# Moving two small products on TensorE: W_v of the first group behind its gate, W_k of the second behind its u

## The chip, the cores and the metric

The kernel runs on all 8 cores of one Trainium2 chip. Each core computes one batch row of 1024 tokens by itself; there is no exchange between cores. The metric is the device time in microseconds of the slowest core.

## The reference

A block of width D = 256 with two branches on one layer norm, added to the input:

```python
xn = layernorm(x)                                   # no weight, no bias
# branch 1: gated linear recurrence, H = 384
gate = xn @ Wg.T;  u = xn @ Wi.T
y     = causal_conv4(u) + conv_b                    # per channel, 4 taps
ig    = sigmoid(y @ lru_Wi.T + bi); rg = sigmoid(y @ lru_Wg.T + bg)
alpha = exp(-8 * softplus(lam) * rg); beta = sqrt(1 - alpha**2 + 1e-6)
h_t   = alpha_t * h_(t-1) + beta_t * ig_t * y_t     # over the 1024 tokens
out1  = (gelu(gate) * h) @ Wo.T
# branch 2: token-shifted feed forward, width 256
xr, xk = mu * xn + (1 - mu) * xn_previous_token
out2  = sigmoid(xr @ W_r) * (relu(xk @ W_k)**2 @ W_v)
result = x + out1 + out2
```

## The kernel before

All tiles hold channels on the 128 partitions and tokens along the free dimension. The 1024 tokens of a core are two groups, A and B, of 512. D is 2 blocks of 128 channels (KD), H is 3 (KH). Every product of branch 1 (Wi, Wg, lru_Wi, lru_Wg, Wo) is made from high and low halves: weight and operand are each split into a rounded part and a remainder, and three of the four part products are summed, so a product with K input blocks takes 3 K matmuls of 512 columns for each output block. The products of branch 2 (W_k, W_r, W_v) are plain fp32, 4 matmuls each; the trace counts each of these twice.

Each engine runs one hand-written order; the engines meet only at semaphores. Nothing is planned at run time: what stands first in an engine's list holds all behind it.

- TensorE (lines 503 to 525): warm-up matmuls, the transposes of A, u of A, W_k of A, W_r of A, gate of A, input gate of A, the transposes of B, recurrence gate of A, u of B, W_v of A, gate of B, recurrence gate of B, input gate of B, W_k of B, W_r of B, W_v of B, Wo of A, Wo of B.
- ScalarE (lines 619 to 677) takes the products out of PSUM: copies, Tanh, Exp, Gelu, Sqrt, each with its table loaded ahead. square_k (575) is a ReLU out of PSUM and a square in SBUF. For B it stands behind the square roots of B (`beta`, line 670).
- VectorE (lines 797 to 899) does the layer norm, the splits, the convolution taps, the scans and the last additions. receptance_times_v (778) multiplies W_v's result by the receptance in place in PSUM; Wo's product is then summed onto it there (`onto`, 481), and finish (784) adds the residual.
- GpSimd computes a few small constants and the reciprocal standard deviation of B.
- SP issues all loads and stores (lines 270 to 300), each behind a wait for a product that tells it when it may start.

PSUM has 8 banks in three tiles: psA and psB of three, psC of two. The tables on lines 95 to 102 say which product of which group uses which tile. W_v of A stays in psC from its product until Wo of A is done, and W_v of B in psB.

Of the kernel before, what the change touches and what calls it, by code (L numbers as in the profile page):

```python
# [5 lines left out]
ALU = mybir.AluOpType  # L6
# [5 lines left out]
P = 128  # L12
# [5 lines left out]
A, B = 0, 1  # L18
# [40 lines left out]
def hawk_rwkv_block(nc: bass.Bass, x: bass.AP, x_t: bass.AP, weights: bass.AP, params: bass.AP, out_t: bass.AP, D, H):  # L59
# [20 lines left out]
    with ExitStack() as ctx:  # L80
# [3 lines left out]
        def sem(name):  # L84
            return ctx.enter_context(nc.semaphore(name))
# [9 lines left out]
        xt_psum = [psC, psB, psC]  # L95
        u_psum = [psA, psB]
        gate_psum = [psA, psA]
        k_psum = [psC, psB]
        r_psum = [psB, psA]
        ig_psum = [psB, psA]  # L100
        rg_psum = [psA, psB]
        v_psum = [psC[:, :, :], psB[:, 0:KD, :]]


        w_hi = sb("w_hi", [P, STOTAL], F32R)
# [71 lines left out]
        def weight(tile, name, k, a, b):  # L177
            n = WCOL[name][2]
            at = SCOL[name] + k * n
            return tile[:, at + a:at + b]  # L180
# [70 lines left out]
        zB_ready = sems("zB_ready", KH)  # L251
        v_ready = sem("v_ready")
        rv_ready = sem("rv_ready")
        oA_ready = sem("oA_ready")
        outA_ready = sem("outA_ready")
        out_stored = sem("out_stored")
# [5 lines left out]
        @block.sync  # L262
        def _(sp_eng):
            def load_weight(name):
                sp_eng.dma_start(raw[name], stored(name)).then_inc(w_loaded[name], 16)

            def load_x(g, n):
                sp_eng.dma_start(x_in[g][:, half_tiles[n], :], x_halves[2 * g + n]).then_inc(x_loaded[g][n], 16)

            load_x(A, 0)  # L270
            load_x(A, 1)
            load_weight("Wi")
            sp_eng.dma_start(par[:, :], params).then_inc(p_loaded, 16)
            load_weight("W_k")
            load_weight("Wg")
            sp_eng.wait_ge(u_ready[0], 1)
            load_weight("W_r")
            sp_eng.wait_ge(xr_ready, 1)
            load_weight("lru_Wi")
            sp_eng.wait_ge(k_ready, 1)  # L280
            load_weight("lru_Wg")
            sp_eng.wait_ge(r_ready, 1)
            load_x(B, 0)
            load_x(B, 1)
            sp_eng.wait_ge(gate_ready, 1)
            load_weight("W_v")
            sp_eng.wait_ge(ig_ready[0], 1)
            load_weight("Wo")

            for g in range(GROUPS):  # L290
                sp_eng.wait_ge(xn_ready, (g + 1) * TT)
                sp_eng.dma_start(x_res[g], xt_groups[g]).then_inc(xres_loaded[g], 16)

            for c in range(KD):
                sp_eng.wait_ge(outA_ready, c + 1)
                sp_eng.dma_start(out_groups[A][:, c, :], acc[A][:, c, :]).then_inc(out_stored, 16)
            for n, (c, t) in enumerate(end_parts):
                sp_eng.wait_ge(outB_ready, n + 1)
                sp_eng.dma_start(out_groups[B][:, c, t], acc[B][:, c, t]).then_inc(out_stored, 16)
            sp_eng.wait_ge(out_stored, 16 * (KD + len(end_parts)))  # L300

        @block.tensor
        def _(pe):
# [35 lines left out]
                    last.then_inc(xt_ready, 1)  # L339

            def transpose_B():
                pe.wait_ge(k_taken, 1)
                for j in range(TT):
                    pe.wait_ge(xn_ready, TT + j + 1)
                    for k in range(KD):
                        last = nc.tensor.transpose(xt_psum[2][:, k, j * P:(j + 1) * P], xn[:, j, k * P:(k + 1) * P],  # L346
                                                   ident[:, :])
                last.then_inc(xt_ready, 1)
# [43 lines left out]
            def project_k(g):  # L392
                if g == A:
                    pe.wait_ge(w_loaded["W_k"], 16)
                    pe.wait_ge(xt_taken, 1)
                else:
                    pe.wait_ge(rg_taken[0], 2)
                    pe.wait_ge(rg_taken[1], 2)
                pe.wait_ge(xk_ready, g + 1)
                for c in range(KD):  # L400
                    last = full_product(k_psum[g][:, c, :], "W_k", c, xk)
                last.then_inc(k_ready, 1)

            def project_r(g):
                if g == A:
                    pe.wait_ge(w_loaded["W_r"], 16)
                    pe.wait_ge(xt_taken, XT_A)
                else:
                    pe.wait_ge(ig_taken[0], 2)
                    pe.wait_ge(ig_taken[1], 2)  # L410
                pe.wait_ge(xr_ready, g + 1)
                for c in range(KD):
                    last = full_product(r_psum[g][:, c, :], "W_r", c, xr)
                last.then_inc(r_ready, 1)
# [51 lines left out]
            def project_v(g):  # L466
                if g == A:
                    pe.wait_ge(w_loaded["W_v"], 16)
                    pe.wait_ge(xt_taken, XT_B)
                else:  # L470
                    pe.wait_ge(k_taken, 2)
                pe.wait_ge(ksq_ready, g + 1)
                for c in range(KD):
                    last = full_product(v_psum[g][:, c, :], "W_v", c, ksq)
                last.then_inc(v_ready, 1)

            def project_out(g, ready):

                K = WCOL["Wo"][1]

                def onto(c, tile, rhs, k, stop=False):
                    return nc.tensor.matmul(v_psum[g][:, c, :], weight(tile, "Wo", k, c * P, (c + 1) * P),  # L482
                                            rhs[g][:, k, :], start=False, stop=stop, skip_group_check=True)

                pe.wait_ge(rv_ready, g + 1)
                if g == A:
                    pe.wait_ge(w_lo_ready["Wo"], 1)
                    pe.wait_ge(z_hi_ready, 1)
                for c in range(KD):
                    for k in range(K):  # L490
                        if g == B and c == 0:
                            pe.wait_ge(zB_hi_ready[k], 1)
                        onto(c, w_hi, z_hi, k)
                        onto(c, w_lo, z_hi, k)
                    if g == A and c == 0:
                        pe.wait_ge(z_lo_ready, 1)
                    for k in range(K):
                        if g == B and c == 0:
                            pe.wait_ge(zB_lo_ready[k], 1)
                        e = onto(c, w_hi, z_lo, k, stop=(k == K - 1))  # L500
                    e.then_inc(ready, 1)
# [8 lines left out]
            project_k(A)  # L510
            project_r(A)
            project_gate(A)
            input_gate(A)
            transpose_B()
            recurrence_gate(A)
            project_u_B()
            project_v(A)
            project_gate(B)
            recurrence_gate(B)
            input_gate(B)  # L520
            project_k(B)
            project_r(B)
            project_v(B)
            project_out(A, oA_ready)
# [3 lines left out]
        def _(act):  # L528
# [121 lines left out]
                decay(A, c)  # L650
            for c in range(KH):
                take_u(B, c)
            square_alpha(A)
            preload_table(ACT.Sqrt, 4)
            beta(A, slice(0, KH)).then_inc(beta_ready, 1)
# [12 lines left out]
            preload_table(ACT.Sqrt, 7)  # L668
            for c in range(KH):
                beta(B, slice(c, c + 1)).then_inc(betaB_ready[c], 1)  # L670
            square_k(B)
            preload_table(ACT.Exp, 8)
            tanh_receptance(B)
            act.wait_ge(ig_ready[KH - 1], 2)
# [5 lines left out]
        def _(dve):  # L680
# [97 lines left out]
            def receptance_times_v(g):  # L778
                dve.wait_ge(r_taken, g + 1)
                dve.wait_ge(v_ready, g + 1)  # L780
                V.scalar_tensor_tensor(out=v_psum[g], in0=acc[g][:, :, :], scalar=1.0, in1=v_psum[g],
                                       op0=ALU.add, op1=ALU.mult).then_inc(rv_ready, 1)

            def finish(g, c, t, ready):

                V.scalar_tensor_tensor(out=acc[g][:, c, t], in0=v_psum[g][:, c, t], scalar=0.5,
                                       in1=x_res[g][:, c, t], op0=ALU.mult, op1=ALU.add).then_inc(ready, 1)

            def softplus_begin():

# [40 lines left out]
            for c in range(KH):  # L831
                low(A, c)
            split_weight("lru_Wg")
            statistics(2, B, every)
            variance(2, every)
            dve.wait_ge(var_ready, 3)
# [19 lines left out]
            low(B, 2)  # L856
            dve.wait_ge(beta_ready, 1)
            V.tensor_tensor(hb[A][:, :, :], hb[A][:, :, :], a2[A][:, :, :], ALU.mult).then_inc(xb_ready, 1)
            receptance_times_v(A)
            dve.wait_ge(xb_ready, 1)  # L860
            for c in range(KH):
                e = V.tensor_tensor_scan(hb[A][:, c, :], alpha[A][:, c, :], hb[A][:, c, :], 0.0, ALU.mult, ALU.add)
# [6 lines left out]
            dve.wait_ge(z_hi_ready, 1)  # L869
            V.tensor_tensor(z_lo[A][:, :, :], z[A][:, :, :], z_hi[A][:, :, :].bitcast(F32), ALU.subtract  # L870
                            ).then_inc(z_lo_ready, 1)
            for c in range(KH):
                dve.wait_ge(betaB_ready[c], 1)
                V.tensor_tensor(a2[B][:, c, :], a2[B][:, c, :], y[:, c, :], ALU.mult).then_inc(by_ready[c], 1)  # L874
# [13 lines left out]
            for c in range(KH):  # L888
                dve.wait_ge(zB_hi_ready[c], 1)
                V.tensor_tensor(z_lo[B][:, c, :], z[B][:, c, :], z_hi[B][:, c, :].bitcast(F32), ALU.subtract  # L890
                                ).then_inc(zB_lo_ready[c], 1)
            dve.wait_ge(xres_loaded[A], 16)
            for c in range(KD):
                dve.wait_ge(oA_ready, c + 1)
                finish(A, c, slice(0, T), outA_ready)
# [87 lines left out]
```

## Time and profile before

| | us |
|---|---|
| time, median of 3 runs | 87.2 (87.13 to 87.82) |
| the profiled execution's own time | 87.81 |
| its span on the slowest core (0) | 86.0 (all cores 85.0 to 86.0) |
| TensorE matmul busy | 80.1 (93%) |
| VectorE busy | 68.6 (80%) |
| ScalarE busy | 59.4 (69%) |
| GpSimd busy | 13.0 (15%) |

Busy time is the union of an engine's instructions in the span of 86.0 us. Matmuls are pipelined, and their ends are modelled, so one matmul is listed longer than the step from one to the next. The time of an execution is longer than its span by what lies around it, here 1.81 us.

### The profile page before, as it was taken

To read this page: it belongs to the slowest core of one execution; us is meant where nothing else is said; L and a number is where in the kernel's file an instruction comes from. 1 tells how busy PE (TensorE), PEld (TensorE's weight loads), DVE (VectorE), ACT (ScalarE), POOL (GpSimd) and SP (SyncE) were. 2 spreads that over 40 slices of the span, in tenths; PEclk is the share of its full clock that TensorE was granted. 3 is DMA by queue.
4 is the path that set the end of the run, shared out by engine and by line. 5 is a ranking of instruction groups with operands and counts; after the bars stand their busy time and mean duration, and the time that the engine had idled before them with its cause. 6 is when DMAs were issued, how large, how long until landed. Compare 5 with 4: busy or idle time off the path is not lost.

```text
span 86.0 us, 965 instructions; the slowest of 8 cores (85.0 to 86.0 us)
## 1 busy us (share of the span) xinstructions
PE 80.1 (93%) x326; PEld 58.8 (68%) x326; DVE 68.6 (80%) x115; ACT 59.4 (69%) x81; POOL 13.0 (15%) x29
## 2 busy tenths in 40 slices
PE   2988999999999998999999999999999999999940
PEld 2978998443878866888864778888874444588820
DVE  0077899999999949699579999999940799899830
ACT  6014896989799464997999997559979998034000
POOL 3000000079888840000000000000000000000000
PEclk9999999999999999999999999999999999999998
DMA  0997000677643056910000000000000000000373
GB/s 14 270 212 232 10 0 0 135 227 205 172 187 96 26 23 216 391 44 0 0 0 0 0 8 0 0 0 0 0 0 0 0 0 0 0 0 0 127 239 122
DMA packets 3140, 6.36 MB, mean 74 GB/s; under 512 B 448, under 2 KB 704, under 8 KB 3136
## 3 DMA queue, kind: packets, MB, share of 16 engines
q1 hardware_dynamic: 3136, 6.31, 26.0%
q8 instruction: 2, 0.03, 0.1%
q14 instruction: 2, 0.02, 0.1%
HBM read 5.26 MB, written 1.05 MB: 73 GB/s over the span
## 4 chain that ended last, share of the span: by engine, by line
PE 58%; POOL 13%; DVE 13%; DMA 4%; issue 4%; ACT 2%; POOLq 1%; DVEq 0%
PE psA L305 23%; PE psB L305 20%; POOL sp L918 5%; PE psC L482 5%; PE psB L482 5%; POOL sp L917 4%; DMA x_in<-x 4%; PE psC L305 4%; DVE stats L693 2%; DVE xk L737 2%; DVE xr L737 2%; PE psC L346 2%; DVE xt_lo L721 1%; DVE xr L730 1%; POOL sp L920 1%
## 5 line engine op out<-in xcount | busy, mean ns | idle before, releaser
L756 DVE SCALAR_TENSOR_TENSOR y<-u,par,y 128x512 f32<-128x512 f32 x18 | 12.7, 746 | 1.6 <-ACT y L564 1.5
L617 ACT ACT_TABLE_LOAD x9 | 11.5, 1283 | 0.9 <-PEq L975 0.7
L305 PE MATMUL psB<-ident 128*128 128x128 f32 x28 | 6.6, 427 | 1.5 <-POOL minus_half L929 1.5
L305 PE MATMUL psA<-xt_hi,w_hi 128*128 128x256 f32 (+1 forms) x24 | 7.2, 369 | 0.0
L305 PEld LDWEIGHTS psB<-ident 128*128 128x128 f32 x28 | 6.2, 332 | 1.5 <-POOL minus_half L929 1.5
L305 PE MATMUL psA<-y_hi,w_hi 128*128 128x512 f32 x18 | 7.1, 394 | 0.0
L305 PE MATMUL psA<-y_hi,w_lo 128*128 128x512 f32 x18 | 7.0, 390 | 0.0
L305 PE MATMUL psA<-xt_hi,w_lo 128*128 128x256 f32 (+1 forms) x24 | 6.4, 334 | 0.0
L693 DVE BATCH_NORM_STATS2 stats<-x_in 128x6 f32<-128x256 f32 x8 | 2.9, 414 | 3.5 <-DMA x_in<-x 3.5
L305 PE MATMUL psA<-xt_lo,w_hi 128*128 128x256 f32 (+1 forms) x24 | 5.5, 336 | 0.0
L305 PE MATMUL psA<-y_lo,w_hi 128*128 128x512 f32 x18 | 5.1, 390 | 0.0
L602 ACT ACTIVATE alpha<-a,half_c 128x512 f32<-128x512 f32 x6 | 4.9, 818 | 0.2
L874 DVE TENSOR_TENSOR a<-a,y 128x512 f32<-128x512 f32 x3 | 1.9, 692 | 3.8 <-ACT a L612 3.8
L305 PEld LDWEIGHTS psA<-xt_hi,w_hi 128*128 128x128 f32 x24 | 4.0, 199 | 1.3 <-DVE w_lo L715 0.6
L305 PE MATMUL psB<-y_hi,w_hi 128*128 128x512 f32 x18 | 4.8, 391 | 0.0
L305 PE MATMUL psB<-y_hi,w_lo 128*128 128x512 f32 x18 | 4.8, 391 | 0.0
L918 POOL TENSOR_TENSOR sp<-sp 128x3 f32<-128x3 f32 x6 | 4.5, 752 | 0.5
L677 ACT ACTIVATE y_hi<-z 128x512 fp32r<-128x512 f32 x3 | 1.8, 633 | 3.8 <-DVE z L887 3.8
L305 PE MATMUL psB<-y_lo,w_hi 128*128 128x512 f32 x18 | 4.4, 389 | 0.0
L305 PEld LDWEIGHTS psA<-xt_hi,w_lo 128*128 128x128 f32 x24 | 3.8, 188 | 0.7 <-issue 0.2
L536 ACT ACTIVATE std<-mean_var,eps_bias 128x2 f32<-128x2 f32 x2 | 0.6, 296 | 5.2 <-DVE mean_var L699 5.2
L305 PEld LDWEIGHTS psA<-xt_lo,w_hi 128*128 128x128 f32 x24 | 3.8, 188 | 0.5
(125 smaller groups left out, 193.1 us busy)
## 6 DMA issues: line engine op xcount, KB each, us to landing
x_in<-x SPq DMA_DIRECT2D x4, 256.0 KB, 3.2
x_in<-x_t SPq DMA_DIRECT2D x2, 512.0 KB, 4.9
z<-weights SPq DMA_DIRECT2D x2, 384.0 KB, 6.0
w_full<-weights SPq DMA_DIRECT2D x3, 256.0 KB, 2.7
out_t<-acc SPq DMA_DIRECT2D x3, 256.0 KB, 2.4
a<-weights SPq DMA_DIRECT2D x1, 576.0 KB, 4.6
hb<-weights SPq DMA_DIRECT2D x1, 576.0 KB, 4.8
w_full<-weights SPq DMA_DIRECT2D x1, 384.0 KB, 3.9
```

Source lines behind the costliest of these rows:

```text
L305: return nc.tensor.matmul(dst, lhs, rhs, start=start, stop=stop)
L346: last = nc.tensor.transpose(xt_psum[2][:, k, j * P:(j + 1) * P], xn[:, j, k * P:(k + 1) * P], ident[:, :])
L482: return nc.tensor.matmul(v_psum[g][:, c, :], weight(tile, "Wo", k, c * P, (c + 1) * P), rhs[g][:, k, :], start=False, stop=stop, skip_gro ...
L602: nc.scalar.activation(alpha[g][:, c, :], a2[g][:, c, :], ACT.Exp, scale=half_c[:, c:c + 1], bias=half_c[:, c:c + 1]).then_inc(alpha_ready, 1)
L617: nc.scalar.activation(table_probe[:, 1 + n:2 + n], table_probe[:, 0:1], function)
L677: nc.scalar.activation(z_hi[B][:, c, :], z[B][:, c, :], ACT.Copy).then_inc(zB_hi_ready[c], 1)
L693: e = V.bn_stats(stats[:, j, :], x_in[g][:, j, :])
L737: e = V.scalar_tensor_tensor(out=dst[:, k, :], in0=xr[:, k, :], scalar=pcol(mu, k), in1=xt[:, k, before], op0=ALU.mult, op1=ALU.add)
L756: V.scalar_tensor_tensor(out=y[:, c, :], in0=u[:, c, at:at + T], scalar=pcol("conv_w", c * TAPS + n), in1=y[:, c, :], op0=ALU.mult, op1=AL ...
L874: V.tensor_tensor(a2[B][:, c, :], a2[B][:, c, :], y[:, c, :], ALU.mult).then_inc(by_ready[c], 1)
L917: after(G.tensor_scalar(sp[:, 6, :], sp[:, 6, :], 1.0 / (2 * n + 1), None, ALU.add))
L918: after(G.tensor_tensor(sp[:, 6, :], sp[:, 6, :], sp[:, 5, :], ALU.mult))
```

## The change

W_v of A is moved on TensorE from behind u of B to behind the gate of A, and its place is taken by W_k of B, which stood behind the input gate of B. The loads follow: W_v is issued where lru_Wg was, lru_Wg and the two halves of B's x one wait later each. On VectorE the product of A's receptance with W_v's result goes ahead of B's statistics and writes to SBUF (`acc` of A) instead of PSUM, so psC is free for the transposes of B, and these wait for it. On ScalarE square_k of B goes ahead of A's square of alpha. Wo of A no longer adds onto W_v's result but starts a sum of its own in psA; a new operation on VectorE adds the residual to half of A's product in SBUF, and finish of A adds that. r and W_k of B use psC.

```diff
-        k_psum = [psC, psB]
-        r_psum = [psB, psA]
+        k_psum = [psC, psC]
+        r_psum = [psB, psC]
...
+        o_psum = [psA[:, 0:KD, :], psB[:, 0:KD, :]]
...
             sp_eng.wait_ge(k_ready, 1)
+            load_weight("W_v")
+            sp_eng.wait_ge(r_ready, 1)
             load_weight("lru_Wg")
-            sp_eng.wait_ge(r_ready, 1)
+            sp_eng.wait_ge(gate_ready, 1)
             load_x(B, 0)
             load_x(B, 1)
-            sp_eng.wait_ge(gate_ready, 1)
-            load_weight("W_v")
             sp_eng.wait_ge(ig_ready[0], 1)
...
             def transpose_B():
-                pe.wait_ge(k_taken, 1)
+                pe.wait_ge(rv_ready, 1)
...
             def project_k(g):
...
-                    pe.wait_ge(rg_taken[0], 2)
-                    pe.wait_ge(rg_taken[1], 2)
+                    pe.wait_ge(xt_taken, XT_B)
...
             def project_r(g):
...
-                    pe.wait_ge(ig_taken[0], 2)
-                    pe.wait_ge(ig_taken[1], 2)
+                    pe.wait_ge(k_taken, 2)
...
             def project_v(g):
...
-                    pe.wait_ge(xt_taken, XT_B)
+                    pe.wait_ge(k_taken, 1)
                 else:
-                    pe.wait_ge(k_taken, 2)
+                    pe.wait_ge(rg_taken[0], 2)
+                    pe.wait_ge(rg_taken[1], 2)
...
             project_gate(A)
+            project_v(A)
             input_gate(A)
             transpose_B()
             recurrence_gate(A)
             project_u_B()
-            project_v(A)
+            project_k(B)
             project_gate(B)
             recurrence_gate(B)
             input_gate(B)
-            project_k(B)
             project_r(B)
...
             for c in range(KH):
                 take_u(B, c)
+            square_k(B)
             square_alpha(A)
...
                 beta(B, slice(c, c + 1)).then_inc(betaB_ready[c], 1)
-            square_k(B)
...
-                V.scalar_tensor_tensor(out=v_psum[g], in0=acc[g][:, :, :], scalar=1.0, in1=v_psum[g],
+                V.scalar_tensor_tensor(out=acc[A][:, :, :] if g == A else v_psum[B], in0=acc[g][:, :, :],
+                                       scalar=1.0, in1=v_psum[g],
                                        op0=ALU.add, op1=ALU.mult).then_inc(rv_ready, 1)
...
             split_weight("lru_Wg")
+            receptance_times_v(A)
             statistics(2, B, every)
...
             V.tensor_tensor(hb[A][:, :, :], hb[A][:, :, :], a2[A][:, :, :], ALU.mult).then_inc(xb_ready, 1)
-            receptance_times_v(A)
...
+            dve.wait_ge(rv_ready, 1)
+            dve.wait_ge(xres_loaded[A], 16)
+            V.scalar_tensor_tensor(out=acc[A][:, :, :], in0=acc[A][:, :, :], scalar=0.5, in1=x_res[A],
+                                   op0=ALU.mult, op1=ALU.add).then_inc(residA_added, 1)
             for c in range(KH):
                 dve.wait_ge(betaB_ready[c], 1)
```

## Rows read from the trace of the kernel before

**Rows 1.** The chain of waits in order of time: start us, us, what.
```profile
44.38 3.43 PE psC L305 x8
...
58.16 6.12 PE psA L305 x27
...
78.72 4.09 PE psB L482 x18
```

**Rows 2.** The timeline around B's transposes: start us, us, engine, line, operation [idle before].
```profile
29.91 2.20 PE L305 MATMUL psB<-y_lo,w_hi 128*128 128x512 f32 x9
...
32.13 1.39 DVE L709 TENSOR_SCALAR xn<-x_in,mean_var,rstd 128x256 f32<-128x256 f32 x4 [1.17 <-POOL rstd L936]
...
32.69 1.32 PE L346 MATMUL psC<-ident,xn 128*128 128x128 f32 x8 [0.58 <-DVE xn L709]
```

**Rows 3.** The timeline of ScalarE from 45 us to 70 us.
```profile
45.57 1.48 ACT L607 ACTIVATE a<-alpha 128x1536 f32<-128x1536 f32 x1
...
48.48 1.57 ACT L612 ACTIVATE a<-a,beta_bias 128x1536 f32<-128x1536 f32 x1
...
52.04 1.46 ACT L573 ACTIVATE z<-psA 128x1536 f32<-128x1536 f32 x1 [0.48 <-PE psA L305]
...
56.90 0.69 ACT L596 ACTIVATE a<-psB,half_bg 128x512 f32<-128x512 f32 x1 [1.89 <-PE psB L305]
...
64.32 0.69 ACT L591 ACTIVATE hb<-psA,half_bi 128x512 f32<-128x512 f32 x1 [0.50 <-PE psA L305]
...
68.27 1.00 ACT L580 ACTIVATE ksq<-psB 128x1024 f32<-128x1024 f32 x1
69.30 1.06 ACT L582 ACTIVATE ksq<-ksq 128x1024 f32<-128x1024 f32 x1
70.38 1.28 ACT L617 ACT_TABLE_LOAD   x1
```

**Rows 4.** The timeline from B's square roots to Wo of B, several engines.
```profile
67.17 1.92 DVE L874 TENSOR_TENSOR a<-a,y 128x512 f32<-128x512 f32 x3 [3.78 <-ACT a L612]
...
74.69 1.23 DVE L781 SCALAR_TENSOR_TENSOR psB<-acc,psB 128x1024 f32<-128x1024 f32 x1 [0.26 <-PE psB L305]
...
76.61 1.78 ACT L677 ACTIVATE y_hi<-z 128x512 fp32r<-128x512 f32 x3 [3.82 <-DVE z L887]
...
77.64 1.89 DVE L890 TENSOR_TENSOR y_lo<-z,y_hi 128x512 fp32r<-128x512 f32 x3
...
79.92 0.84 PE L482 MATMUL psB<-y_lo,w_hi 128*128 128x512 f32 x3
```

**Rows 5.** The timeline from 18 us to 29 us: loads, rounding, input gate, split.
```profile
18.33 0.33 SPq L265 DMA_DIRECT2D hb<-weights  x1
...
23.20 1.17 ACT L531 ACTIVATE w_hi<-hb 128x1152 fp32r<-128x1152 f32 x1 [0.40 <-DMA hb<-weights]
...
25.79 1.54 PE L305 MATMUL psB<-y_hi,w_hi 128*128 128x512 f32 x6
...
27.68 1.35 DVE L715 TENSOR_TENSOR w_lo<-hb,w_hi 128x1152 fp32r<-128x1152 f32 x1
```

**Rows 6.** The timeline of VectorE: A's first use of its square roots.
```profile
52.56 1.75 DVE L858 TENSOR_TENSOR hb<-hb,a 128x1536 f32<-128x1536 f32 x1
```

**Rows 7.** The timeline of TensorE's end: core 2, then core 4.
```profile
80.93 0.84 PE L482 MATMUL psB<-y_lo,w_hi 128*128 128x512 f32 x3
...
81.23 0.84 PE L482 MATMUL psB<-y_lo,w_hi 128*128 128x512 f32 x3
```

**Rows 8.** Windows: us, PE, PEld, DVE, ACT, POOL busy, PEclk; core 2, then 4.
```profile
84.00:84.20 0.20, 0.00 (x0) 0.00 (x0) 0.00 (x0) 0.00 (x0) 0.00 (x0) 0.96 0.08 21
84.20:84.40 0.20, 0.00 (x0) 0.00 (x0) 0.00 (x0) 0.00 (x0) 0.00 (x0) 0.50 0.00 0
...
86.80:87.00 0.20, 0.00 (x0) 0.00 (x0) 0.00 (x0) 0.00 (x0) 0.00 (x0) 0.81 0.00 0
```

**Rows 9.** DMA issues: out<-in, queue, count, KB each, median us from issue to landing.
```profile
out_t<-acc SPq DMA_DIRECT2D x3, 256.0 KB, 2.4
```

More of the change, by code:

```diff
@@ L253, in hawk_rwkv_block @@
         rv_ready = sem("rv_ready")
+        residA_added = sem("residA_added")
         oA_ready = sem("oA_ready")
@@ L479, in project_out, with onto @@
                 K = WCOL["Wo"][1]
[L481 to L486, printed above, removed]
+                def onto(c, tile, rhs, k, start=False, stop=False):
+                    return nc.tensor.matmul(o_psum[g][:, c, :], weight(tile, "Wo", k, c * P, (c + 1) * P),
+                                            rhs[g][:, k, :], start=start and g == A, stop=stop,
+                                            skip_group_check=(g == B))
+                if g == B:
+                    pe.wait_ge(rv_ready, 2)
+                else:
+                    pe.wait_ge(ig_taken[0], 2)
+                    pe.wait_ge(ig_taken[1], 2)
                     pe.wait_ge(w_lo_ready["Wo"], 1)
@@ L492, in project_out @@
                             pe.wait_ge(zB_hi_ready[k], 1)
-                        onto(c, w_hi, z_hi, k)
+                        onto(c, w_hi, z_hi, k, start=(k == 0))
                         onto(c, w_lo, z_hi, k)
@@ L780, in receptance_times_v @@
                 dve.wait_ge(v_ready, g + 1)
-                V.scalar_tensor_tensor(out=v_psum[g], in0=acc[g][:, :, :], scalar=1.0, in1=v_psum[g],
+                V.scalar_tensor_tensor(out=acc[A][:, :, :] if g == A else v_psum[B], in0=acc[g][:, :, :],
+                                       scalar=1.0, in1=v_psum[g],
                                        op0=ALU.add, op1=ALU.mult).then_inc(rv_ready, 1)
             def finish(g, c, t, ready):
-                V.scalar_tensor_tensor(out=acc[g][:, c, t], in0=v_psum[g][:, c, t], scalar=0.5,
-                                       in1=x_res[g][:, c, t], op0=ALU.mult, op1=ALU.add).then_inc(ready, 1)
+                V.scalar_tensor_tensor(out=acc[g][:, c, t], in0=o_psum[g][:, c, t], scalar=0.5,
+                                       in1=acc[A][:, c, t] if g == A else x_res[B][:, c, t],
+                                       op0=ALU.mult, op1=ALU.add).then_inc(ready, 1)
             def softplus_begin():
@@ L891, in _ @@
                                 ).then_inc(zB_lo_ready[c], 1)
-            dve.wait_ge(xres_loaded[A], 16)
+            dve.wait_ge(residA_added, 1)
             for c in range(KD):
```

## The prediction

> **What bounds the kernel now.** I read the chain of waits first, because the engine totals do not say where the order decides. From 32.69 us to 82.81 us it is TensorE alone, product after product with no step of another engine between them [rows 1]; the reader is to see the pieces that matter: W_v of group A (3.43 us, from 44.38), the input gate of B (ending at 58.16 + 6.12 = 64.28) and the last product, Wo of B (18 matmuls in 4.09 us, so one step is 0.227 us). Then the timeline around 32 us: the nine last matmuls of A's input gate start at 29.91 and take nine steps, to 31.95; the transposes of B start at 32.69, when the first normalised tile is there [rows 2]. These 0.74 us are the only hole in TensorE's row after the start.
>
> Next I read ScalarE from 45 us on, because the change puts work there. It waits for TensorE three times: 0.48 us before the Gelu of B, 1.89 before B's recurrence gate, 0.50 before the last tanh of B's input gate [rows 3]. Last comes the row of B's recurrence behind that gate: VectorE waits 3.78 us for the first square root and then runs without a pause, but for 0.26 us before its product with W_v's result, up to the last low half at 77.64 + 1.89 = 79.53. TensorE takes that low half as the third of the group that starts at 79.92, so at 79.92 + 2 x 0.227 = 80.37 [rows 4]. So a second chain runs beside the critical one and ends only 0.84 us ahead of it. The first high half is there at 76.61 + 1.78 / 3 = 77.20.
>
> **The change part by part.** Times below are those of before plus a shift.
>
> *W_v of A moves from behind u of B to behind A's gate product.* The eight matmuls cost 3.43 us in either place. In the new one they stand ahead of the hole at 32 us: TensorE now arrives there at 31.95 + 3.43 = 35.38 and finds the tiles ready, if VectorE is in time. So everything of B, transposes first, starts 3.43 - 0.74 = 2.69 us later, and TensorE's own order is 0.74 us shorter.
>
> VectorE now has receptance times v ahead of B's statistics. W_v is done at 25.79 + 3.43 + about 0.2 = 29.4, VectorE is done with the last weight at 27.68 + 1.35 = 29.03 [rows 5], and the operation costs 1.23 us by its twin of B [rows 4]: 30.6 instead of about 29.0. The tiles come at 32.13 + 1.6 to 33.52 + 1.6 = 35.1 at the latest, and TensorE wants the last of them at about 36.2. I cost it at nothing; its cover is W_v's 3.43 us, and without it the 1.6 us would go to the transposes. ScalarE's wait before A's input gate only becomes longer.
>
> *DMA order.* W_v takes the place of lru_Wg at 18.33, lru_Wg goes behind r (the gate product's 18 steps ahead of 25.79, so 21.7), x of B behind the gate (about 26), Wo and the residual x 3.43 us later with the input gate. ScalarE already waited 0.40 us for lru_Wg, though it was issued at 18.33 and wanted at 22.8, so it landed after some 4.8 us. Landing 4.8 us after 21.7 it comes at 26.5, ScalarE rounds it in 1.17, and VectorE wants it at 27.68 [rows 5]: between nothing and 0.1 us late, and the tiles have about 1 us to spare. ScalarE's Gelu and Exp table follow 3.3 us later and still end before A's input gate, which is 3.43 us later too. x of B is wanted at 30.6, over 4 us after its issue. Taken: 0.
>
> *W_k of B moves from behind the input gate to where W_v of A stood.* Same eight matmuls, 3.43 us; xk and the bank are long ready. For TensorE the sum is nought, but the work behind B's input gate shrinks by 3.43 us, so TensorE reaches Wo of B at 78.72 - 0.74 = 77.98. The chain beside it has not become shorter: it starts at B's input gate, which is 2.69 us later.
>
> *Its ReLU and square move on ScalarE ahead of A's square of alpha, and this is where a wait is added.* ScalarE is free there at 45.57 + 2.69 = 48.26, but the product ends at 44.38 + 3.43 + 2.69 = 50.50. It stands for 2.24 us, then works 1.03 + 1.08 = 2.11 us by the starts of the same two instructions and of the next [rows 3]. Queued behind are A's square, A's square roots, the Gelu of B and all of B's tanh. They start 4.35 us behind TensorE's shift. The three waits of ScalarE (0.48 + 1.89 + 0.50 = 2.87) absorb part; 1.48 us is left at the last tanh. Who waits: VectorE for A's square roots, which end at 48.48 + 1.57 + 2.69 + 4.35 = 57.09 instead of 50.05, against a start at 52.56 before [rows 3, 6]; that costs A's row some 2 us after the shift, hidden because Wo of A comes only at 77.98 less 18 steps, about 73.9. The Gelu of B could have begun at 52.04 - 0.48 = 51.56; it ends at 51.56 + 2.69 + 4.35 + 1.46 = 60.06, and TensorE wants its bank at 58.16 + 2.69, less a weight load, about 60.7: just in time. And B's square roots come 2.69 + 1.48 = 4.17 us later than before. That the two operations are gone behind the square roots gives nothing: only the tanh of r stands behind them.
>
> *The rest.* A's residual is added in an operation of its own, 1024 columns, 1.23 us by the row of receptance times v, in VectorE's wait ahead of B's square roots; without that cover it would lengthen B's row by as much. Wo of A writes psA; its two waits are over by then. The bank waits of W_k, r and v end earlier than TensorE arrives. Cost 0.
>
> *The sum.* B's square roots +4.17, the 0.26 us wait for W_v's result is absorbed: +3.91 for the halves of z. The first high half comes at 77.20 + 3.91 = 81.11, and TensorE, there at 77.98, stands for 3.1 us. The last low half comes at 79.53 + 3.91 = 83.44 and was used at 80.37: +3.1 us on the end at full clock.
>
> *The clock of the last product.* No row of before has a hole of 3 us in TensorE's work, so I look past its end. Core 2's last matmuls start at 80.93 and end at 81.77, and its granted clock goes from 1.00 to 0.50 (2.4 to 1.2 GHz) at about 84.2; core 4's end at 82.07 and its clock falls at about 86.9 [rows 7, 8]. Over the eight cores the fall comes 2.4 to 4.9 us after the last matmul, on four of them within 2.8 us. A hole of 3.1 us is inside that: some cores should start Wo of B at half clock, and the slowest core sets the time. The bounds: nothing, if no core falls; at most 18 steps of 0.454 from 81.11, which end at 89.28 instead of 83.44 + 10 x 0.227 = 85.71, so 3.6 us. How long the clock stays low no row shows; I take the nine matmuls directly behind the hole at half and the other nine at full clock: 81.11 + 4.09 + 2.05 = 87.25, so 1.5 us. The Trainium skill ("TensorE: Matmul & The Clock Gate", Why this matters for your kernels) speaks against the change here: it warns that an idle stretch between bursts of matmuls puts the array back to half clock. By that the sum is +4.6, by a clock that stays at 1.00 it is +3.1.
>
> *Stores.* A's results leave just ahead of B's. One store lands 2.4 us after its issue [rows 9]; at worst that much is queued in front of the last ones, at best nothing. A's are issued some 2 us earlier, under the last nine matmuls: I take 0.
>
> **The sum against the time.** 3.1 + 1.5 = 4.6 us on a span of 86.0 and an execution of 87.81. That execution is the slow end of the runs shown; on their median, 87.2, it gives 91.8.
>
> **The rivals.** (1) Forecast: B's row late, clock falls, 91.8. (2) B's row late, clock stays: 87.2 + 3.1 = 90.3; for it, four of eight cores held on longer than 2.8 us; against it, one fallen core is enough. (3) ScalarE is not late, because W_k's result is taken earlier than I think or the three waits are worth more: then B's row is 2.69 - 0.26 = 2.43 us later, the low half at 81.96, +1.6, so 88.8, with a hole of 1.7 us that no core's clock answers. Against it, the ReLU stands ahead of A's square in one queue. (4) On the other side: TensorE's order sets the end and the closed hole is won, 87.2 - 0.74 = 86.5. It decides if the halves of z come no more than 0.1 us later than before (0.84 us for no change); against it, B's transposes alone are 2.69 us later and nothing in B's row became shorter. (5) lru_Wg lands over 1 us later than 26.5; each further microsecond delays tiles, transposes and all of B. At 2 us late it is 1 us more than the forecast, 92.8.
>
> **How the numbers follow.** (1) 0.55, (2) 0.22, (3) 0.10, (4) 0.08, (5) 0.05. What a measurement of this kernel can tell from no change is about 1%; the 86.5 of (4) is 0.8% under the median, so of its 0.08 I put 0.05 within 1% and 0.03 on faster. The range goes from 89.6, midway between (2) and (3), to 87.2 + 3.1 + 3.6 = 93.9, the upper bound of the clock. Cases (1) to (3) and (5) are slower by over 1%: 0.92.
>
> **What would show it.** Right: the chain of waits leaves TensorE at about 77 to 81 us for VectorE and ScalarE; the ReLU stands at about 50.5 with an idle of 2.2 us before it; the hole before Wo of B is about 3 us; the transposes have none; some cores show a granted clock of 0.50 in Wo of B. Wrong: TensorE unbroken to the end, or a hole at B's transposes or input gate, which would mean that VectorE's new order, lru_Wg or the Gelu is the late one.

## The result and the profile after

The changed kernel takes 91.91 us in the median (91.19 to 92.23, 6 runs) beside 87.56 us for the kernel before in the same runs: a ratio of 1.048, with a 95% interval of 1.043 to 1.052. The change makes the kernel slower by 4 to 5%. Executions in a slower state, which any kernel here can meet, are left out of all medians, ratios and means in this document: 94.52 us of the kernel before, 104.11 of fill_hole, 97.42 of wv_alone and 92.40 of wk_alone. Profiled was an execution of 91.79 us.

First its eight cores: the span of each and its mean granted clock.

```profile
core 0: 87.6 us, clock 1.000
...
core 2: 88.8 us, clock 0.981
...
core 5: 90.0 us, clock 0.957
```

The eight spans no longer agree: the cores at 1.000 have the shortest, the core at 0.957 has the longest. Over all 6 executions, 48 spans of a core: 16 at a clock of 0.985 or more have a mean of 87.8 us; 32 at 0.981 or less have a mean of 89.1, and the lowest clocks (0.957 and 0.958) belong to spans of 90.0 to 90.4. In the kernel before, 104 spans of a core (13 executions run beside the experiments) have a mean of 85.26, and none is under a clock of 0.985. So there are two losses: 2.5 us on a core that kept its clock, and more on the others, of which the slowest sets the time.

Next the share of the chain of waits by engine, and its pieces in order of time (core 5; start us, us, what).

```profile
PE 47%; ACT 24%; DVE 17%; issue 4%; DMA 3%; DVEq 0%; ACTq 0%
```

```profile
28.53 6.15 PE psB L307 x27
34.69 0.87 PE psC L348 x8
...
45.91 3.45 PE psC L307 x8
...
49.38 1.04 ACT ksq L585
50.44 1.06 ACT ksq L587
51.50 1.38 ACT a L612
...
69.16 0.62 ACT a L617
...
69.81 1.26 DVE a L885 x2
...
78.89 0.64 ACT y_hi L682
...
79.66 7.13 PE psB L483 x18
```

Before, TensorE alone set the end from 32.69 us on [rows 1]. Now the chain leaves it at 49.36, as soon as W_k of B is done (45.91 + 3.45), and stays on ScalarE and VectorE for 30 us. The first steps on ScalarE are the ReLU and the square that the change put there. Wo of B takes 7.13 us instead of 4.09 [rows 1].

The timeline of core 5 shows the places that the prediction named. Core 5 here runs 0.85 us ahead of the core in the rows of before: its W_v begins at 24.94, where A's input gate began at 25.79 [rows 5], and ahead of that nothing in TensorE's order was changed. So 0.85 is added to a time of this fence before it is set against one of before.

```profile
24.94 3.60 PE L307 MATMUL psC<-ksq,w_full 128*128 128x512 f32 x8
...
26.74 1.35 DVE L720 TENSOR_TENSOR w_lo<-hb,w_hi 128x1152 fp32r<-128x1152 f32 x1
...
28.65 1.22 DVE L786 SCALAR_TENSOR_TENSOR acc<-acc,psC 128x1024 f32<-128x1024 f32 x1 [0.56 <-PE psC L307]
...
34.52 1.03 PE L348 MATMUL psC<-ident,xn 128*128 128x128 f32 x8
...
49.38 1.03 ACT L585 ACTIVATE ksq<-psC 128x1024 f32<-128x1024 f32 x1 [2.16 <-PE psC L307]
...
57.29 1.44 ACT L578 ACTIVATE z<-psA 128x1536 f32<-128x1536 f32 x1
...
60.15 0.67 ACT L601 ACTIVATE a<-psB,half_bg 128x512 f32<-128x512 f32 x1
60.86 0.82 ACT L607 ACTIVATE alpha<-a,half_c 128x512 f32<-128x512 f32 x1
61.58 0.67 ACT L601 ACTIVATE a<-psB,half_bg 128x512 f32<-128x512 f32 x1
...
66.39 1.25 ACT L596 ACTIVATE hb<-psA,half_bi 128x512 f32<-128x512 f32 x2
...
69.06 1.93 ACT L617 ACTIVATE a<-a,beta_bias 128x512 f32<-128x512 f32 x3
...
78.89 1.18 ACT L682 ACTIVATE y_hi<-z 128x512 fp32r<-128x512 f32 x2 [5.46 <-DVE z L898]
...
79.66 0.76 PE L483 MATMUL psB<-y_hi,w_hi 128*128 128x512 f32 x1 [2.84 <-ACT y_hi L682]
80.22 0.63 PE L483 MATMUL psB<-y_hi,w_lo 128*128 128x512 f32 x1
80.65 0.63 PE L483 MATMUL psB<-y_hi,w_hi 128*128 128x512 f32 x1
...
85.34 0.53 PE L483 MATMUL psB<-y_hi,w_hi 128*128 128x512 f32 x1
```

The transposes of B (34.52) have no wait any more. ScalarE stands for 2.16 us before the ReLU; its three waits of before, at the Gelu, the first tanh and the last tanh [rows 3], are gone. TensorE stands for 2.84 us before Wo of B, and then steps by 0.43 us (80.22 to 80.65) instead of 0.227.

The granted clock of that stretch, from windows (us; PE, PEld, DVE, ACT, POOL busy; PEclk; DMA share; GB/s), two on core 2, then three on core 5:

```profile
80.00:82.00 2.00, 2.00 (x5) 1.54 (x5) 2.00 (x5) 0.73 (x2) 0.00 (x0) 0.50 0.00 0
82.00:84.00 2.00, 2.00 (x8) 1.61 (x7) 1.49 (x3) 0.00 (x0) 0.00 (x0) 0.79 0.31 119
...
80.00:82.00 2.00, 2.00 (x6) 1.52 (x6) 2.00 (x4) 0.66 (x2) 0.00 (x0) 0.50 0.00 0
82.00:84.00 2.00, 2.00 (x6) 1.58 (x5) 1.06 (x3) 0.00 (x0) 0.00 (x0) 0.50 0.35 133
84.00:85.50 1.50, 1.50 (x5) 1.14 (x4) 0.64 (x1) 0.00 (x0) 0.00 (x0) 0.50 0.47 178
```

Both cores work on Wo of B at 0.50 (1.2 GHz) behind the hole. Core 2 has its full clock back between 82 and 84 us, core 5 only after 85. The Trainium skill ("TensorE: Matmul & The Clock Gate", Why this matters for your kernels) warns that a long gap between bursts of matmuls returns the array to half clock. Cores 2 and 5 agree with it, while core 0 had a hole as long (2.81 us) and kept 1.00:

```profile
79.59 0.47 PE L483 MATMUL psB<-y_hi,w_hi 128*128 128x512 f32 x1 [2.81 <-ACT y_hi L682]
```

### The profile page after: what moved, and what is told of

It is laid out like the page before. It is cut to its first block, busy times and chain, and to the rows that moved or that the text cites. A ratio compares the mean times of both kernels' runs of the same rounds, so it can differ in the third digit from the quotient of the medians.

```text
span 90.0 us, 968 instructions; the slowest of 8 cores (87.6 to 90.0 us)
## 1 busy us (share of the span) xinstructions
PE 81.7 (91%) x326; PEld 59.9 (67%) x326; DVE 69.9 (78%) x116; ACT 58.8 (65%) x81; POOL 13.0 (14%) x29
## 3 DMA queue, kind: packets, MB, share of 16 engines
HBM read 5.26 MB, written 1.05 MB: 70 GB/s over the span
## 4 chain that ended last, share of the span: by engine, by line
PE 47%; ACT 24%; DVE 17%; issue 4%; DMA 3%; DVEq 0%; ACTq 0%
PE psB L307 15%; PE psC L307 12%; PE psA L307 12%; PE psB L483 8%; ACT L622 6%; DMA x_in<-x 3%; ACT a L612 3%; DVE hb L893 3%; ACT a L617 2%; DVE hb L889 2%; ACT hb L596 2%; ACT a L601 2%; ACT alpha L607 2%; DVE stats L698 2%; DVE xk L742 2%
## 5 line engine op out<-in xcount | busy, mean ns | idle before, releaser
L307 PE MATMUL psC<-xk,w_full 128*128 128x512 f32 x16 | 7.3, 597 | 0.6 <-DVE xk L742 0.6
L307 PE MATMUL psB<-ident 128*128 128x128 f32 x28 | 5.8, 390 | 1.5 <-POOL minus_half L940 1.5
L307 PEld LDWEIGHTS psB<-ident 128*128 128x128 f32 x28 | 5.5, 301 | 1.5 <-POOL minus_half L940 1.5
L483 PE MATMUL psB<-y_hi,w_hi 128*128 128x512 f32 x6 | 3.8, 633 | 2.8 <-ACT y_hi L682 2.8
L307 PEld LDWEIGHTS psC<-xk,w_full 128*128 128x128 f32 x16 | 3.0, 189 | 3.7 <-issue 3.6
L307 PE MATMUL psB<-y_hi,w_hi 128*128 128x512 f32 x18 | 5.2, 414 | 0.0
L483 PEld LDWEIGHTS psB<-y_hi,w_hi 128*128 128x128 f32 x6 | 1.9, 322 | 3.7 <-issue 3.2
```

What stands on the lines that cost most here:

```text
L307: return nc.tensor.matmul(dst, lhs, rhs, start=start, stop=stop)
L483: return nc.tensor.matmul(o_psum[g][:, c, :], weight(tile, "Wo", k, c * P, (c + 1) * P), rhs[g][:, k, :], start=start and g == A, stop=sto ...
```

## The experiments

Each starts from the changed kernel. The theory under test: B's row of work is late because of what now stands ahead of it, on TensorE and, through the ReLU, on ScalarE; the clock falls because TensorE stands idle for it. The rivals: the clock alone makes the loss; ScalarE alone makes it; or W_v's move, not W_k's, is what costs.

| run | time us | before us | ratio (95%) |
|---|---|---|---|
| the change | 91.91 | 87.56 | 1.048 (1.043 to 1.052) |
| fill_hole | 91.76 | 87.41 | 1.052 (1.045 to 1.058) |
| fill_short | 89.94 | 87.36 | 1.029 (1.025 to 1.032) |
| square_behind_gelu | 89.91 | 87.41 | 1.026 (1.019 to 1.033) |
| square_filled | 88.80 | 87.36 | 1.018 (1.013 to 1.023) |
| wv_alone | 86.99 | 87.41 | 0.995 (0.991 to 0.998) |
| wk_alone | 90.15 | 87.41 | 1.034 (1.026 to 1.042) |
| half_wv | 86.55 | 87.36 | 0.990 (0.987 to 0.993) |

**The clock: fill the hole with matmuls whose result nobody reads (fill_hole, then fill_short with 3).**

```diff
             project_out(A, oA_ready)
+            pe.wait_ge(rg_taken[KH - 1], 2)
+            for _ in range(6):
+                mm(psB[:, 2, :], ident[:, :], w_full[:, 0:T], start=True, stop=True)
             project_out(B, oB_ready)
```

> The changed kernel with six fp32 matmuls of 512 columns into an unused bank between Wo of A and Wo of B, about 2.6 us of work in a hole of about 3 us; their result is not used. It separates the clock from the late chain. Theory (the late chain costs about 2.4 us and the half clock behind the hole another 2.3 us on the slowest core): the granted clock stays at 1.00 on every core to the end of Wo of B, the matmuls of Wo of B come at steps of 0.23 us, and the time is about 90.0 us, 2.5 to 3% slower than before. By the split of the prediction (3.1 and 1.5 us) it would be 90.6. Rival (the clock does not matter, the waits for the halves of z set the pace): no change against the changed kernel, 91.9.

The filler on a core of fill_hole, from the timeline:

```profile
77.09 5.32 PE L308 MATMUL psB<-w_full,ident 128*128 128x512 f32 x12
...
79.28 1.78 ACT L686 ACTIVATE y_hi<-z 128x512 fp32r<-128x512 f32 x3 [5.45 <-DVE z L902]
...
81.84 0.80 PE L484 MATMUL psB<-y_hi,w_hi 128*128 128x512 f32 x1
```

Six fp32 matmuls of 512 columns took 5.32 us, 0.86 us each by the step, about twice the hole. Wo of B began at 81.84, some 2 us after its first high half was there (79.28 + 1.78 / 3 = 79.87). So the time says nothing on the price of the clock. But the clock stayed at 0.995 or more on every core of its three executions. The same with three:

> The changed kernel with three fp32 matmuls of 512 columns into an unused bank between Wo of A and Wo of B, their result not used. In the run with six of them the filler took 5.3 us instead of 2.6, so Wo of B started 2 us after its halves were there, and the late start hid what the clock gives back. Three take about 2.6 us and end before the first half comes. Theory (the late chain costs about 2.5 us of span and the fallen clock about 2.2 more on the slowest core): granted clock 1.00 on all cores in Wo of B, spans of all cores near the 87.8 us that the cores of the changed kernel with a full clock have, time about 89.9 us, 2.5 to 3.2% slower than before. Rival (the waits for the halves set the pace whatever the clock): as the changed kernel, about 92.

```profile
77.35 2.74 PE L308 MATMUL psB<-w_full,ident 128*128 128x512 f32 x6
...
80.31 0.47 PE L484 MATMUL psB<-y_hi,w_hi 128*128 128x512 f32 x1 [0.22 <-ACT y_hi L686]
```

Now the filler ends 0.22 us before the product can start, so it delays nothing. All 32 spans of a core, at clocks of 0.992 or more, lie between 87.5 and 88.3, mean 87.87: that is what full-clock cores of the changed kernel have without filler (87.8). The ratio falls from 1.048 to 1.029. So the clock cost 0.019 x 87.4 = 1.7 us of the time (the intervals allow 1.1 to 2.2), and 0.029 x 87.4 = 2.5 us remain that the clock does not explain.

**ScalarE: put the ReLU and the square of W_k's result behind the Gelu of B.**

```diff
                 take_u(B, c)
-            square_k(B)
             square_alpha(A)
...
             gelu_gate(B)
+            square_k(B)
```

> The changed kernel with one thing moved: on ScalarE the ReLU and square of W_k's result of B stand behind the Gelu of B instead of ahead of A's square of alpha. Nothing is left out. Theory (two chains: B's row behind the input gate sets the end, and ScalarE's wait for W_k lengthens it): the 2.2 us wait and most of the 2.1 us of work go, since ScalarE had waits of 0.48, 1.89 and 0.50 us there before. B's square roots are then late only by B's own later start, about 2.0 to 2.4 us; the end comes 1.2 to 1.6 us later than in the kernel before, the hole ahead of Wo of B shrinks to about 1.6 us and no core's clock falls: 1.2 to 1.8% slower than before, some 88.8 us. Rival (the hole has another cause than ScalarE's queue, such as VectorE's order): as the changed kernel, 4 to 5% slower. Rival (TensorE's order sets the end once ScalarE is not late): 1% faster than before.

```profile
54.05 1.46 ACT L578 ACTIVATE z<-psA 128x1536 f32<-128x1536 f32 x1 [0.48 <-PE psA L307]
55.41 1.02 ACT L585 ACTIVATE ksq<-psC 128x1024 f32<-128x1024 f32 x1
...
58.94 0.67 ACT L601 ACTIVATE a<-psB,half_bg 128x512 f32<-128x512 f32 x1
...
66.33 0.69 ACT L596 ACTIVATE hb<-psA,half_bi 128x512 f32<-128x512 f32 x1 [0.50 <-PE psA L307]
...
79.03 0.47 PE L483 MATMUL psB<-y_hi,w_hi 128*128 128x512 f32 x1 [1.73 <-ACT y_hi L682]
```

Here the Gelu and the last tanh again wait 0.48 and 0.50 us for TensorE, as before [rows 3]; only the wait of the first tanh is used up by the two operations. ScalarE is no longer late at the square roots of B. The hole is 1.73 us. 28 of the 32 spans of a core kept full clock, with a mean of 86.75, so ScalarE's queue was worth 87.8 - 86.75 = 1.0 us. The other 4, spread over 3 of the 4 executions, were at 0.974 to 0.976 with spans of 87.8 to 88.4. They set the time of those three. The expectation had ruled such a fall out. The hole of 1.73 us was read in the fourth execution, where no core fell; it took 88.89 us. With two filler matmuls in the hole:

> The kernel in which ScalarE's ReLU and square of B stand behind the Gelu of B, with two fp32 matmuls of 512 columns (about 1.7 us, result not used) in its hole of 1.7 us ahead of Wo of B. In that kernel single cores fell to half clock in three of four executions. Theory (ScalarE's wait was worth about 1 us, and what it still shows beyond 1.6% is the clock): clock 1.00, all spans 86.3 to 87.3, time about 88.8, 1.4 to 1.8% slower than before. Rival (its scatter has another source): as without the filler, 2.6% slower with the same scatter.

```profile
77.06 1.88 PE L308 MATMUL psB<-w_full,ident 128*128 128x512 f32 x4
...
78.95 0.47 PE L484 MATMUL psB<-y_hi,w_hi 128*128 128x512 f32 x1
```

No core falls (0.993 or more), the mean span stays (86.77), and the ratio is 1.018 instead of 1.026. Neither the clock nor ScalarE is the whole of it: 0.0176 x 87.4 = 1.5 us are left with both taken away.

**Which of the two moves costs: W_v alone (wv_alone), W_k alone (wk_alone).**

```diff
             project_u_B()
-            project_k(B)
             project_gate(B)
             recurrence_gate(B)
             input_gate(B)
+            project_k(B)
...
-            square_k(B)
             square_alpha(A)
...
                 beta(B, slice(c, c + 1)).then_inc(betaB_ready[c], 1)
+            square_k(B)
```

> W_v of A moved as in the change, with its DMA order, rv in SBUF and the residual's own operation; W_k of B and its ReLU and square stay where they were before (r of B in psA, Wo of A in psC). Nothing is left out. Theory (the cost comes from W_k, which adds 3.43 us ahead of B's gates, while W_v was ahead of them in either place): TensorE wins the hole of about 1 us at 32 us, but loses part of it again ahead of B's recurrence gate, where it waits some 0.5 us for y of B, whose start is later by W_v; 0.5% faster than before to the same. Rival (the prediction's wording: W_v ahead of B's transposes makes all of B 2.4 to 2.7 us late, and B's row sets the end): 1.5 to 2.5% slower than before.

Its chain of waits:

```profile
50.32 0.35 DVE y_hi L769
...
50.80 6.44 PE psB L307 x27
...
77.80 4.09 PE psB L484 x18
```

Slightly faster than before: a ratio of 0.995, spans of 84.88 in the mean of 72 against 85.26. The end is TensorE's again, Wo of B has its 4.09 us back, and no core falls. Core 2 here runs 0.47 us ahead of the rows of before (its W_v begins at 25.32), so B's transposes, at 34.94, are 2.7 us late here too. Yet B's recurrence gate, at 50.80 + 0.47 = 51.27 against 52.00 in the trace of before, is 0.7 us early, since nothing took the place of W_v ahead of it, and W_k of B stands again between B's gates and Wo of B. What keeps the gain small is in the chain: with no product left between u and gate of B, TensorE waits 0.3 us for the convolution's taps (y_hi) at the recurrence gate, and its 27 matmuls take 6.44 us where those of B's input gate took 6.12 [rows 1]. The other half of the change:

```diff
-            project_v(A)
             input_gate(A)
...
             project_u_B()
-            project_k(B)
+            project_v(A)
             project_gate(B)
+            project_k(B)
             recurrence_gate(B)
...
             gelu_gate(B)
+            square_k(B)
```

> The kernel before with W_k of B moved ahead of B's recurrence gate and W_v of A, its loads and the transposes' wait where they were; so that W_k has a free bank it stands behind the gate of B, rv of A goes to SBUF behind B's second rounded y on VectorE, and the ReLU and square stand behind the Gelu of B. Nothing is left out. Theory (W_k ahead of B's gates is the cost): the hole at the transposes of B is as before, the input gate of B is 3.4 us later, a hole of about 1.6 us stands ahead of Wo of B with the clock at 1.00, and the time is 2.0 to 2.8% slower than before, about 89.8. Rival (W_v's place is the cost): no difference from before.

```profile
31.98 1.32 PE L348 MATMUL psC<-ident,xn 128*128 128x128 f32 x8 [0.53 <-DVE xn L714]
...
54.73 6.16 PE psB L307 x27
60.89 6.13 PE psA L307 x27
...
59.63 0.69 ACT L601 ACTIVATE a<-psB,half_bg 128x512 f32<-128x512 f32 x1 [1.23 <-PE psB L307]
...
79.76 0.47 PE L483 MATMUL psB<-y_hi,w_hi 128*128 128x512 f32 x1 [1.74 <-ACT y_hi L682]
```

B's transposes are where they were, with their wait of 0.53 us, and W_v of A is behind u of B as before. Of TensorE's order only W_k of B has moved, and the ratio is 1.034, above the 2.0 to 2.8% expected, as the clock did not stay at 1.00 everywhere: 29 of 32 spans of a core kept full clock, with a mean of 87.6, 2.3 us over before, and 3 fell (of the execution left out, 4 of 8).

At the first tanh ScalarE waits 1.23 us for TensorE, and the two gates (54.73 and 60.89 in the chain) follow each other and W_k without a pause: they are late because the 3.43 us of W_k stand ahead of them. Core 1 here runs 0.71 us ahead of the rows of before (31.98 against 32.69 [rows 2]), so B's input gate is 60.89 + 0.71 - 58.16 = 3.44 us late [rows 1]. Less the 0.26 us wait for W_v's result that is absorbed [rows 4] and the 0.84 us by which B's row ended ahead of TensorE, that is 2.3 us, the loss measured. So W_k's place is what costs, and W_v's is not. W_v's move gains beside it too: square_behind_gelu, which has both moves and the ReLU in the same place (W_k one product earlier), has full-clock spans of 86.75, 0.85 less than wk_alone.

**Half of W_v in the hole, the other half where it was (half_wv).**

```diff
             project_gate(A)
-            project_v(A)
+            project_v_A(0)
             input_gate(A)
             transpose_B()
             recurrence_gate(A)
             project_u_B()
-            project_k(B)
+            project_v_A(1)
             project_gate(B)
             recurrence_gate(B)
             input_gate(B)
+            project_k(B)
             project_r(B)
```

> W_v of A cut in two: the product of its first output block stands behind A's gate, in the hole ahead of B's transposes, the second behind u of B where the whole one stood before; rv of A in two halves to SBUF; W_k of B and its ReLU and square where they were before. Nothing is left out. Theory (the hole ahead of B's transposes is worth about 1 us, W_v as a whole gives half of it back ahead of B's recurrence gate because y of B is late by what W_v overfills the hole, and nothing else is in the way): half of W_v overfills it by 0.6 us only, so y is in time, and the time is 0.7 to 1.2% less than before, about 86.6 us. Rival (the gain of W_v alone has another source than the hole, or the halves of z become the bound at once): 0.5% less, as with the whole W_v moved, or no gain.

```profile
33.34 1.32 PE L350 MATMUL psC<-ident,xn 128*128 128x128 f32 x8 [0.22 <-DVE xn L726]
...
45.02 1.72 PE psC L309 x4
...
77.64 4.09 PE psB L495 x18
```

The first line is from the timeline, the others are from the chain of waits. The chain is TensorE's from the transposes to the end, with the second half of W_v (1.72 us) between u and gate of B, and TensorE waits only 0.2 us ahead of the transposes. The ratio is 0.990; the spans have a mean of 84.38 (48) against 85.23. This version is faster than both kernels; than the one before, by 1%.

## Why the prediction was right or wrong

**The time** (91.8, measured 91.91) came from two terms whose mechanisms held, a late row of B and a fallen clock. In differences the forecast was too high: 4.6 us against 0.048 x 87.4 = 4.2 measured; the late row was put at 3.1 and measured 2.5, the clock at 1.5 and measured 1.7. That the total agrees so closely is luck: the kernel before took 87.56 us beside the changed one, 0.36 more than the median that the sum was added to.

**The hole before B's transposes.** Right at the transposes: 34.52 + 0.85 - 32.69 = +2.68, forecast 2.69. Mis-sized behind them: in before, the transposes themselves were paced by the tiles (1.32 us [rows 2]); now all tiles are there and they take 0.87. By W_k's start, 45.91 + 0.85 against 44.38 [rows 1], the rest of B is 2.4 us later, so about 1.0 us of waiting was taken out of TensorE's order, not 0.74.

**The loads and VectorE's new order**, costed at nothing: right. The split of lru_Wg began at 26.74 + 0.85 = 27.59, as before [rows 5] and without a wait; receptance times v began at 29.5 (forecast 29.4), and the transposes did not wait.

**ScalarE's wait.** The ReLU stood at 49.38 + 0.85 = 50.23 (forecast 50.50) behind an idle of 2.16 us (2.24), so the mechanism was right. Its size further on was not: B's square roots came 69.06 + 0.85 - 66.43 = 3.48 us later (66.43 is their start in the trace of before), not 4.17 us. Of these 0.69 us, 0.3 are the transposes'. The rest is mostly in the sentence that the three waits of ScalarE "(0.48 + 1.89 + 0.50 = 2.87) absorb part": I took their idle alone. An ACTIVATE that waits for nothing also starts before the last one has ended: the tanh at 61.58 starts 0.10 us ahead of the end of the exponential (60.86 + 0.82). So each wait that vanished gave about 0.1 us more. The Trainium skill ("ScalarE: Activation LUTs", What ACT_TABLE_LOAD costs) states that back-to-back ACTIVATEs overlap by about 93 ns. These rows agree.

**The end at full clock.** "+3.1" was too much: the halves of z came 78.89 + 0.85 - 76.61 = 3.13 us later (forecast 3.91), the hole was 2.84 instead of 3.1, and fill_short measured +2.5.

**The clock.** "The nine matmuls directly behind the hole at half" were put at 1.5 us, against 1.7 by fill_short: the size held, but the count was taken from no row and did not. Steps of 0.43 us run from 79.66 to 85.34 on core 5, some 13 matmuls, six or seven on core 2, none on core 0.

**The attribution was wrong.** The prediction charged B's lateness to W_v ("everything of B, transposes first, starts 3.43 - 0.74 = 2.69 us later") and said of W_k's move "For TensorE the sum is nought". Alone, the two moves show otherwise: wv_alone has that delay of the transposes and is 0.5% faster, wk_alone lacks it and is 3.4% slower. By its own move W_v leaves its old place ahead of B's gates, so these are not late; it is W_k, put into that place, that makes them late. And W_k of B was the work that TensorE did while B's row ran on VectorE and ScalarE. Moved ahead of B's gates, it no longer covers that row.

**The rivals.** Rival (3) did not come: ScalarE was late. But its condition was made in square_behind_gelu, and its words "a hole of 1.7 us that no core's clock answers" were wrong: 4 of 32 spans of a core lost clock in that kernel. With the clock held by filler, its 1.6 us over before are close to the 1.5 of square_filled. Rival (2), 90.3, is close to fill_short's 89.94. Rivals (4) and (5) are out: TensorE's order does not set the end, and lru_Wg was not late.

What stays open is what decides which cores fall: in the profiled execution holes of 2.80 to 2.84 us left three cores at 1.00 and took five to 0.50.

## What to carry to other kernels

A product that hides another engine's row is worth its cover, not only its own time: before moving one forward in a full queue, look at what runs beside its old place, and how much earlier that chain ended (here 0.84 us). A hole is worth what fits into it and no more: 1.7 us of W_v in the hole gained 1%, the whole 3.4 us half of that, as it left the taps without cover. A hole made near the end of TensorE's order can be paid twice, once as waiting and once as the clock behind it, and the slowest of the eight cores sets the time for all.

## What the hardware showed unexpectedly

In the kernel whose hole is 1.73 us where it was profiled, 4 of 32 spans of a core lost clock (mean clock 0.974 to 0.976); in the changed kernel, with holes of about 2.8 us where it was profiled, 32 of 48 did. In the profiled execution with the short hole no core fell, so no trace shows that fall itself. The fall is by core, not by die: core 0 at 1.000, core 2 at 0.981 and core 5 at 0.957 are of one execution. Core 6 of it stepped by 0.24 to 0.30 us through the first four matmuls of Wo of B and by 0.43 only from the fifth, 1.05 us behind its hole. Matmuls without a reader, placed in the hole, kept the clock at 0.992 or more on all 64 spans of fill_short and square_filled, at no cost where they ended before the data came. Those two runs were on another chip than square_behind_gelu; fill_hole, on the same chip as that one, kept 0.995 or more on all 24.
